# Dense experts: the low parts of the weighed activations on GpSimd, between its weight splits

## What was changed

GpSimd makes the low part of every unit (`low`), and VectorE no longer does. In the window of expert e, GpSimd goes through the units; after the low part of unit U/4 it splits the first weights of expert e + 1, after that of unit U/2 the second weights. Before, it split the weights of expert e in the window of e, and had nothing else to do there.

```diff
             @block.gpsimd
             def _(pool):
+                def low(e, u):
+                    n = e * U + u
+                    pool.wait_ge(*a_high(n + 1))
+                    pool.tensor_tensor(a_lo[:, u % 4, :], a_f[:, u % 4, :], a_hi[:, u % 4, :].bitcast(F32), ALU.subtract)\
+                        .then_inc(a_made.sem, 1)
+
                 def window(e, s, first=False, last=False):
-                    if not first:
-                        pool.wait_ge(*weights.slot[s](16 * loads * (e // 2 + 1)))
-                        if old(e, 2):
-                            pool.wait_ge(*up_full((e - 1) * U))
-                        weights.split_w1(pool, e, s)
-                        if old(e, 2):
-                            pool.wait_ge(*down_done((e - 1) * U))
-                        weights.split_w2(pool, e, s)
+                    for u in range(U):
+                        low(e, u)
+                        if u == U // 4 and not last:
+                            pool.wait_ge(*weights.slot[1 - s](16 * loads * ((e + 1) // 2 + 1)))
+                            if not first:
+                                pool.wait_ge(*up_full(e * U))
+                            weights.split_w1(pool, e + 1, 1 - s)
+                        if u == U // 2 and not last:
+                            if not first:
+                                pool.wait_ge(*down_done(e * U))
+                            weights.split_w2(pool, e + 1, 1 - s)
...
-                def low(n, u):
-                    dve.wait_ge(*a_high(n + 1))
-                    dve.tensor_tensor(a_lo[:, u % 4, :], a_f[:, u % 4, :], a_hi[:, u % 4, :].bitcast(F32), ALU.subtract)\
-                       .then_inc(a_made.sem, 1)
-
...
-                        if not (first and u < behind + 1):
-                            low(e * U + u - behind - 1, (u - behind - 1) % U)
                     if last:
                         for u in range(U - behind, U):
                             weigh(e, s, u, False)
-                        for u in range(U - behind - 1, U):
-                            low(e * U + u, u)
```

## What the kernel has to compute

```python
# layer 0
h = jax.nn.silu(xf @ W1e + b1e)
y = h @ W2e + b2e
return (acc + we[:, None] * y, None)
# layer 1
h1 = jnp.einsum('th,efh->tef', x, w1)
h3 = jnp.einsum('th,efh->tef', x, w3)
inter = jax.nn.silu(h1) * h3 * g[:, :, None]
y = jnp.einsum('tef,ehf->th', inter, w2)
# layer 2
a = jax.nn.gelu(g, approximate=False) * xh * geglu_mult[:, None, :]
yexp = jnp.einsum('etf,edf->etd', a, fc2_w) + fc2_b[:, None, :]
y = jnp.einsum('etd,te->td', yexp, comb)
```

## Baseline

| what | value |
|---|---|
| time, median of 3 | 2303.88 us (2302.92 to 2307.21) |
| profiled execution | 2306.66 us, its span 2304.9 us |
| mean granted TensorE clock | 0.897 |
| busy: PE, DVE, ACT, POOL | 83%, 72%, 53%, 42% of the span |
| `a_low_e`, L1733 on DVE | x324, 259.9 us, mean 802 ns |
| `weighed_e`, L1728 on DVE | x196, 145.8 us, mean 744 ns (gated stages) |
| `a_high_e`, L1674 on ACT | x324, 199.4 us, mean 615 ns |
| PE before `y_ps`, L91 | idle 17.2 us, 17.1 of it released by `a_low_e` |
| first dense stage | about 577 to 767 us |
| second dense stage | about 1115 to 1410 us |
| third dense stage | about 1513 to 1672 us |

### Profiler output for the unedited kernel

How to read it: one execution, slowest core, us unless ns; L and a number is a source line. 1 busy time by engine, 2 the same in 40 slices (tenths; PEclk the granted TensorE clock), 3 DMA queues, 4 the chain that set the end, 5 groups by cost and what they waited for, 6 DMA issues and landing times. The chain is left out here.

```text
span 2304.9 us, 32717 instructions
## 1 busy us (share of the span) xinstructions
PE 1914.6 (83%) x10140; PEld 1243.9 (54%) x10140; DVE 1653.8 (72%) x3079; ACT 1231.4 (53%) x2186; POOL 967.7 (42%) x1601
## 2 busy tenths in 40 slices
PE   5999999994999789995799996569969999997460
PEld 4655555552777434443577774348755555654360
DVE  4778777773999546663799994569967777775752
ACT  3666666652788535553455554345556666663330
POOL 4466666661222133332212100024357777774435
PEclk8999999996999759996899996679979999999585
DMA  4132222221220000000211000034312333333352
GB/s 150 11 32 28 28 29 28 28 24 25 103 73 28 2 9 1 1 1 13 83 61 52 27 10 3 4 101 147 120 32 26 32 35 34 32 34 24 138 144 68
DMA packets 109262, 104.80 MB, mean 45 GB/s; under 512 B 23260, under 2 KB 90647, under 8 KB 108439
## 3 DMA queue, kind: packets, MB, share of 16 engines
q1 hardware_dynamic: 105784, 94.61, 20.7%
q0 software_dynamic: 3328, 8.33, 1.2%
HBM read 74.36 MB, written 11.80 MB: 37 GB/s over the span
## 5 line engine op out<-in xcount | busy, mean ns | idle before, releaser
L774 ACT ACTIVATE probs_t<-p_ps 128x512 f32<-128x512 f32 (+3 forms) x512 | 258.0, 517 | 214.5 <-PE p_ps L650 198.1
L840 DVE TENSOR_REDUCE neg_max<-s_ps 128x1 fp32r<-128x512 f32 (+3 forms) x512 | 296.4, 579 | 71.6 <-PE s_ps L633 43.6
L1733 DVE TENSOR_TENSOR a_low_e<-weighed_e,a_high_e 128x512 fp32r<-128x512 f32 (+1 forms) x324 | 259.9, 802 | 0.3
L664 PE MATMUL o_ps<-probs_t,v 128*64 128x512 f32 (+3 forms) x1024 | 234.4, 537 | 2.3 <-POOL probs_t L526 2.1
L91 PE MATMUL up_ps<-h_high_e,w_high_e 128*128 128x512 f32 (+1 forms) x520 | 209.9, 404 | 19.5 <-DVE h_low_e L1757 19.2
L1674 ACT CAST a_high_e<-weighed_e 128x512 fp32r<-128x512 f32 (+1 forms) x324 | 199.4, 615 | 41.7 <-DVE weighed_e L1728 41.0
L646 PE MATMUL p_ps<-q_parts,k_parts_a 128*128 128x512 f32 (+3 forms) x512 | 216.4, 423 | 0.0
L1460 POOL TENSOR_TENSOR w_high_e<-w_slot_e,zeros 128x256 fp32r<-128x256 f32 (+3 forms) x49 | 63.2, 1290 | 364.4 <-PE up_ps L93 213.4
L93 PE MATMUL up_ps<-h_high_e,w_low_e 128*128 128x512 f32 (+1 forms) x520 | 206.9, 398 | 0.0
L92 PE MATMUL up_ps<-h_low_e,w_high_e 128*128 128x512 f32 (+1 forms) x520 | 206.6, 397 | 0.0
L630 PE MATMUL s_ps<-k_parts_a,q_parts 128*128 128x512 f32 (+3 forms) x512 | 184.6, 361 | 11.8 <-DVE z_inverse L854 11.5
(11 more groups left out here) (364 smaller groups left out, 4492.5 us busy)
## 6 DMA issues: line engine op xcount, KB each, us to landing
g_slot_e<-g_rows SPq DMA_DIRECT2D x66, 512.0 KB, 3.8
h_feat<-z_inverse SPq DMA_DIRECT2D x512, 32.0 KB, 2.8
slots_in<-zeros SPq DMA_DIRECT2D x16, 256.0 KB, 4.6
wq_slot<-l_wq SPq DMA_DIRECT2D x64, 64.0 KB, 2.3
wk_slot<-l_wk SPq DMA_DIRECT2D x64, 64.0 KB, 2.0
w_slot_e<-l_w SPq DMA_DIRECT2D x16, 256.0 KB, 2.8
sl_w<-l_w SPq DMA_DIRECT2D x4, 1024.0 KB, 9.7
se_xb<-slots_in SPq DMA_DIRECT2D x16, 256.0 KB, 4.5
```

The costliest lines, as they stand in the source:

```text
L664: mm = pe.matmul(o_ps[half(h), g % 2, seen(c)], core.v[:, batch(g) * Q + c, f:f + DV], pt[:, j % 4, c, seen(c)], start=c == 0, stop=c == Q ...
L774: act.activation(pt[:, j % 4, i, seen(i)], p_ps[:, i % 2, seen(i)], ACT.Exp).then_inc(probs.sem, 1)
L840: dve.tensor_reduce(nm[:, j % 2, i:i + 1], s_ps[:, i % 2, 0:keys(i)], AX_X, ALU.max, negate=True)\
L1733: dve.tensor_tensor(a_lo[:, u % 4, :], a_f[:, u % 4, :], a_hi[:, u % 4, :].bitcast(F32), ALU.subtract)\
```

## Timing with the edit

The edit cost 8.0% of the run time.

The kernel takes 2489.56 us after the change (median of 4, 2488.36 to 2492.2) against 2305.55 us before it (median of 4 runs of the same measurement), a ratio of 1.0796 with a 95% interval of 1.0773 to 1.0819: 184 us slower. The prediction was 2392 us with a range of 2362 to 2428. The direction was right; the size was less than half of what came.

A forecast was written before the change was run, and what follows sets the result against it. The prediction took turns of GpSimd and VectorE on a shared resource, 1.8 us a unit besides the splits, to bound the dense stages. Stage terms of +72, +3 and about +13 summed to +88 us: 2392 us, range 2362 to 2428.

The forecast's parts named there:

- The shared read: Dense stages: GpSimd and VectorE take turns on two-SBUF-tile operations, 0.6 + 1.2 = 1.8 us a unit; first stage 262 us, +72.
- the four splits of an expert: First stage: four split operations of 1.0 to 1.2 us, 4.5 us for each expert but the first.
- the move of the splits to mid-expert itself costs nothing: Dense stages: buffers are free by then and four units between up and down projection cover the delay; no time added.
- the sum of the work: Third stage: 68 x 1.8 + 16 x 2.8 = 167 us plus its ends against 159, about +13 us.
- a lower TensorE clock: First stage, risk upwards: TensorE, busy about 70%, may be granted a lower clock; no size given.
- the sum: Second stage: 128 x 1.8 + 7 x 5.9 = 272 us, just above TensorE's need; estimated +3 us.
- The other side: GpSimd and VectorE overlap, TensorE's 15 us of waits vanish, kernel 2289 us; faster by over 0.2% given 0.04.

## Review

### Why the prediction was wrong

The kernel lost 184 us, nearly all in the three expert layers (the dense stages): 61 us in the first, 23 in the second, 97 in the third. The main cause is the order in GpSimd's queue in the third stage: the split of the next expert's weights stood behind a low part that comes only after the current expert's last up projection. With that order alone changed, the stage was 80 us shorter and the kernel 74, the stretches ahead of the stage coming out 6 us longer.

**The shared read was right as a mechanism, and its terms were mis-sized.** The forecast read from the kernel before that VectorE and GpSimd take turns when VectorE's operation reads two tiles in SBUF, and charged 0.6 + 1.2 us for each unit (one block of tokens and hidden features). For the first stage it gave 262 us; the stage took 251.9 (191.3 before). With VectorE's weighing reading one operand from PSUM instead, same size and count, in a kernel that leaves out the activation, the stage took 202.9 us, the low part fell from 1.62 to 1.29 us and the weighing from 1.50 to 0.69 us. The Trainium skill states this rule in "SBUF — State Buffer", section "Who interferes with whom": "A DVE instruction with two SBUF inputs contends with a GpSimd instruction that reads SBUF", and it calls the shared port pair an exclusive lock; these runs agree. In the kernel before, a VectorE low part that was issued 0.4 us after a GpSimd subtraction of 896 columns took 2.60 us and ended 0.54 us after that subtraction.

The nearness of 262 to 252 is in part luck. A turn of both took 1.6 to 1.7 us and not 1.8: the rows that the forecast had read gave 1.15 us for GpSimd once VectorE was done and 0.55 us for VectorE once GpSimd was done, together 1.70, but it charged the longer times of undisturbed operations. And the four splits of an expert took 6.2 us where it had 4.5, since they take turns with the weighing too. Half of one expert's splits in the kernel after, 587.09 to 590.21:

```profile
587.09 1.49 POOL L1460 TENSOR_TENSOR w_high_e<-w_slot_e,zeros 128x512 fp32r<-128x512 f32 x1
588.65 1.59 POOL L1462 TENSOR_TENSOR w_low_e<-w_slot_e,w_high_e 128x512 fp32r<-128x512 f32 x1
590.21 6.36 POOL L1602 TENSOR_TENSOR a_low_e<-weighed_e,a_high_e 128x512 fp32r<-128x512 f32 x4
```

With both measured, 128 x 1.62 + 7 x 6.2 = 251 us.

**The step that failed: "the move of the splits to mid-expert itself costs nothing", since "the four units between up and down projection cover the delay".** It priced each stage by the sum of GpSimd's and VectorE's work and asked of the new place of the splits only whether the buffers were free and whether TensorE could bear a late low part, not when the next expert's weights would be ready. In the third stage, with four units an expert, the place decides. A split for the next expert is queued on GpSimd behind the low part of unit 1; ScalarE makes the high part of that unit behind the activation of unit 3; so the split starts only when TensorE has no up projection of this expert left. TensorE waited 62.8 us for split weights, 3.8 to 5.2 us ahead of 15 of the 16 later experts. The forecast gave the stage +13 us; it grew by 97 (149.3 to 246.0). Moving the first weights' split ahead of the low part of unit 0 (and the second weights' behind that of unit 1), with the same work, brought it to 166.4 us and the kernel from 2489.6 to 2415.6. That is 80 us of the stage's 97 and the largest single part of the 184. The 17 us that were left are close to the 13 that the sum of the work had given.

**The clock came on top, in another stage than feared.** The forecast named a lower TensorE clock in the first stage as a risk; there it was 0.94, and 0.96 in the second. In the third it was 0.85: in the expert that starts at 1717.30, after a wait of 3.85 us, the matmuls started 0.43 us apart instead of 0.23 (granted clock 0.52 from 1717.30 to 1720.35), and returned to 0.23 after seven of them. That is 3.05 us against 7 x 0.23 = 1.6, so an estimated 1.4 us an expert, 23 us of the 80. TensorE's busy time for the same 614 matmuls points the same way: 180.3 us, and 155.5 with the order changed. "TensorE: Matmul & The Clock Gate" of the Trainium skill, Part 1, gives the gated clock two states, 1.2 and 2.4 GHz; the two distances, 0.43 and 0.23 us for the same matmul, fit them.

**In the second stage the sum was nearly right and missed the delay.** It gave +3 us; the stage grew by 23 (283.4 to 306.5), with GpSimd idle for a fifth of it. The split of 896 columns holds GpSimd for 4.1 us, the low parts wait behind it, and TensorE stood for 2.8 us. With the same splits in six pieces between the low parts the stage took 291.3 us. With nearly all split work left out it took 276.3 us, 7 less than before the change; but the kernel before, which does all of it, itself has six waits of about 1 us behind its splits. So about 15 us were the block, and 8 were left where the forecast had 3.

**The other side did not come.** The forecast named 2289 us for the case that the two engines overlap and TensorE's waits for low parts vanish. Those waits grew instead, from 17 to 66 us.

By stage the forecast had 72 + 3 + 13 = 88 us and the runs 60.6 + 23.1 + 96.7 = 180: it was 104 us short in the two stages where the place of the splits mattered, and 11 too high in the first.

### What to carry to other kernels

Before an operation goes to another engine, write down for one period what it now stands behind in that engine's queue, and follow each of those back to the engine that is to be kept busy; a prefetch that stands behind work of the current round is no prefetch. The fewer units a round has, the more this counts: with the first weights split after a quarter of the units, TensorE had no wait for them in rounds of 16 units, and in rounds of 4 the place of the splits cost 80 us. And count the SBUF operands of what runs on VectorE beside a new GpSimd stream: with two, a pair that takes 0.69 and 1.29 us undisturbed took 1.6 to 1.7 us in turns; with one operand in PSUM, each kept its own time.

### What the runs showed of the hardware

The exclusion by two SBUF operands works in both directions: beside GpSimd's low parts a 0.69 us weighing took 1.50 us on average, and beside the weighing a 1.29 us low part took 1.62. A turn of both costs less than the sum of the two alone, 1.6 to 1.7 us against 1.98, as the one that waits needs only 0.55 or 1.15 us once the other is done. The gated product of the second stage, which reads PSUM and SBUF, kept 0.69 us before and after. Not expected was how evenly TensorE's half clock returned in the third stage, with a wait of about 4 us in 15 of 16 experts (0.85 over the stage); with a wait of 0.58 us or less in each, in the run with the order changed, the clock stayed at 0.99.
